# Layer 0's low weight parts by accumulating DMA, with other places for transfers, one routing mask and the recurrence, in a two-layer gated cross-attention and mixture-of-experts kernel

## The chip, the cores and the metric

The kernel runs on one core of one Trainium2 chip. The metric is the device time of one execution in microseconds (us); less is better. The core's engines each run their own queue of instructions and wait for each other through semaphores: TensorE (PE in the profile), VectorE (DVE), ScalarE (ACT), GpSimd (POOL) and SyncE (SP), which here only issues transfers.

## What is computed

`x` has 8 batches of 128 rows and 256 channels, `ctx` the same shape. Each sublayer adds `tanh(gate)` times its output to `x`:

```python
x = x + tanh(g_xattn[0]) * long_convolution(ctx, ctx, layernorm(x), ssm_kernel, D)
x = x + tanh(g_ffn[0])   * moe_64_experts_top6(layernorm(x))      # sigmoid scores, capacity 128
x = x + tanh(g_xattn[1]) * wkv_recurrence(time_decay, time_first, k=layernorm(x), v=ctx)
x = x + tanh(g_ffn[1])   * moe_8_experts_top2(layernorm(x))       # softmax scores
```

The weight products of both expert layers are computed in three terms: each float32 operand is split into a high part (rounded to fp32r) and a low part (what is left), and high*high + high*low + low*high is summed. So every weight needs a `hi` and a `lo` tile in SBUF.

## The kernel before

Everything lives in SBUF, and the order of the work on each engine is written out by hand. There are three stages.

**Convolution** (from the start to about 45 us, its rest to 77 us). 32 units `k`; unit `k` is `conv(k)` on TensorE (banks U, then DN), a product `prod` and a sum `oc` on VectorE (`unit(k)`). The inputs of two units are the outer products `z_of(v)`, v = k // 2, made on GpSimd, three of them (`Z_DVE`) on VectorE by `outer`. The first four windows of taps (`tz`) need `patch`, two VectorE operations each, which reads `tz` and `small`. `o_turn(p)` turns sums back on TensorE, and `add_conv(p)` adds them to `x`. `o_turn(2)` and `o_turn(3)` wait until all 16 sums of the second half are there.

**Layer 0** (steps m = 0 to 3 of 9 groups g each) and **layer 1** (m = 4 to 7 of 7 groups). A step is a pair of batches, 256 rows. All groups are numbered through by `q`; in text, (m, g) is a group. For each `q` TensorE runs `up(q)` (24 matmuls of 128x256 for a full group), then small things, then `down(q - 6)` (12 matmuls; 6 for group 0 of layer 0). In between, ScalarE makes `silu(q)` and `high(q-5)` (tile `hT_hi`), VectorE `act_of(q)` (tile `av`), GpSimd `weigh` (`av` times its gate rows G) and `low(q-5)` (`hT_lo`). `down(0)` also waits for both `add_conv` of the second half.

Routing for step m + 1 runs during step m: `stats` (VectorE), `rstd` (GpSimd), `normed` (ScalarE), `pre` (TensorE turns, ScalarE `turned`, GpSimd `xT_low`), `logits` (TensorE), `exp0` or `exp1`, then on VectorE `sigmoid` (lines 1187 and 1188), `best` and `chosen0`, which ends with the mask `maskb` (line 1214). Then `places` (TensorE counts ranks, line 934), `gating0` (GpSimd), `weights0` (VectorE, `g_tok`), `gT` (TensorE). The tables `FIRST`, `LATER`, `LAYER1` give the group g at which each is placed. In step 0 the convolution's last units (`CONV_AT`) run between the groups.

The recurrence of pair p starts in step p + 2: `stats2`, `rstd2`, `normed2` (tile `xn2`), `kT` (TensorE), `ek_of`, `with_values`, two scans, two reciprocals `inverse(p, 0)` and `inverse(p, 1)` (line 1312, 128x256 each), `divided(p)` (GpSimd), `yT(p)` (TensorE) and `add_y(p)` (line 1324). `stats(n)` of a layer 1 step waits for `add_y`. `add(n)` (line 1264) adds the expert output, and the first `down` of a step waits for the `add` of the step before. Tables `WKV0`, `WKV1`, `WKV1_LAST` give the groups.

**Layer 0's weights** (`w0`, 12,800 columns, 6.5 MB) come as 8 transfers of 800 KB into `w0_raw`, which is the same SBUF as `w0_lo`. They are split in 16 pieces of 800 columns: `high0(m)` on ScalarE copies `w0_raw` to `w0_hi`, then `low0(m)` on GpSimd (m < 12) or `last0(m)` on VectorE (m = 12 to 15) writes `w0_lo = w0_raw - w0_hi` in place. Four `high0` run before `normed(0)`, the rest between layer 0's first groups. `up` and `down` wait for as many low pieces as they read.

Of the kernel before, what the change touches and what calls it, by code (L numbers as in the profile page):

```python
# [24 lines left out]
ZR, PR = 3, 3  # L25
Z_DVE = ((0, 0), (0, 1), (1, 0))
PATCHED = 2
# [17 lines left out]
QN = QS[STEPS]  # L45
# [118 lines left out]

# [26 lines left out]
def build(nc, small_d, x, ctx_t, ctx_rev, conv_pad, w0, w1, taps_d, gate_d, out):  # L193
    es = ExitStack()
    with es:
# [6 lines left out]
        def sem(name):  # L202
            return es.enter_context(nc.semaphore(name))
# [176 lines left out]

        def pieces0(columns):
            return -(-columns // PC0)

        def waits_low0(engine, columns):

            n = pieces0(columns)
            engine.wait_ge(s0_lo, min(n, LOW_POOL))
            if n > LOW_POOL:
                engine.wait_ge(s0_last, n - LOW_POOL)

# [13 lines left out]
        def _(sp):  # L404
# [97 lines left out]
        def _(pool):  # L502
# [111 lines left out]
            def gating1(n):  # L614
# [65 lines left out]
        def _(act):  # L680
# [160 lines left out]
        def _(pe):  # L841
# [192 lines left out]
            for q in range(QN + LAG):  # L1034
                m, g = place(min(q, QN - 1))
                if q < QN:
# [8 lines left out]
                    if m < STEPS - 1:  # L1045
# [24 lines left out]
        def _(dve):  # L1070
# [99 lines left out]
            def add_conv(p):  # L1170
# [166 lines left out]
            for q in range(QN):  # L1337
# [143 lines left out]
```

## Time and profile before

| | |
|---|---|
| median of 3 runs | 353.17 us (353.14 to 353.47) |
| the profiled execution | 353.46 us, its span in the trace 351.4 us |
| TensorE busy | 329.7 us (94%) |
| VectorE, ScalarE, GpSimd busy | 219.8, 167.5, 222.3 us |
| TensorE's share of the chain that ended last | 73% |
| bytes moved | 33.4 MB |

The trace covers one execution. The span is from its first to its last instruction; what lies around it (2.1 us here) isn't seen. A busy share is an average over stages; what holds the end back is read from the waits of the engine that is busiest.

### The profile page before, as it was taken

Reading aid. Unit: us, or ns where it says so; the run is one execution under the profiler, and the core shown is the slowest. Engines: PE = TensorE matmul, PEld = TensorE weight load, DVE = VectorE, ACT = ScalarE, POOL = GpSimd, SP = SyncE. Lnnn points to the kernel's source line nnn. Section 1 sums busy time; section 2 is a strip of 40 time slices with the busy share of each in tenths; the row PEclk is TensorE's granted clock in tenths of the full one; section 3 lists DMA queues with packets and bytes.
Section 4 is the critical chain, followed back from the end, with each engine's and each line's share of the span. In section 5 each row is a group of like instructions: output and inputs, shape, how many; then the busy total and the mean of one; then the engine's idle time right before and its main releaser. Section 6 shows DMA issues by size and latency. Waiting matters only on the chain.

```text
span 351.4 us, 6931 instructions
## 1 busy us (share of the span) xinstructions
PE 329.7 (94%) x2596; PEld 320.6 (91%) x2596; DVE 219.8 (63%) x441; ACT 167.5 (48%) x284; POOL 222.3 (63%) x223
## 2 busy tenths in 40 slices
PE   0999999995999999999999999998989799999996
PEld 0788789995999999999999999998989799999996
DVE  3999997567372656987588663878148733522353
ACT  2460294541256249643776449563775236332222
POOL 3698799993997366927496667987674443324210
PEclk9999999998799999999999999999999999999999
DMA  6996000217333203221246641213021122031200
GB/s 196 374 415 258 0 2 0 86 44 253 114 97 85 62 0 99 63 60 32 72 148 187 209 143 49 62 60 70 11 59 33 60 60 65 17 103 39 53 30 30
DMA packets 25712, 33.38 MB, mean 95 GB/s; under 512 B 3984, under 2 KB 22352, under 8 KB 25680
## 3 DMA queue, kind: packets, MB, share of 16 engines
q1 hardware_dynamic: 25648, 32.93, 30.1%
q8 instruction: 20, 0.33, 0.4%
q14 instruction: 12, 0.10, 0.1%
q10 hardware_dynamic: 32, 0.02, 0.0%
HBM read 31.57 MB, written 1.37 MB: 94 GB/s over the span
## 4 chain that ended last, share of the span: by engine, by line
PE 73%; issue 7%; DVE 7%; POOL 6%; ACT 5%; DMA 1%; SPq 0%; DVEq 0%; ACTq 0%; POOLq 0%
PE U L974 36%; PE DN L1007 21%; PE U L880 3%; PE U L882 3%; PE U L883 3%; PE M L843 3%; POOL hT_lo L575 2%; DMA tz<-in_conv_pad 1%; PE DN L880 1%; PE DN L882 1%; PE DN L883 1%; PE M L927 1%; POOL xT_lo L557 1%; ACT hT_hi L784 1%; DVE sil L1249 1%
## 5 line engine op out<-in xcount | busy, mean ns | idle before, releaser
L974 PE MATMUL U<-xT_hi,w_hi 128*128 128x256 f32 x488 | 128.2, 285 | 0.0
L974 PE MATMUL U<-xT_hi,w_lo 128*128 128x256 f32 x488 | 126.2, 281 | 0.0
L575 POOL TENSOR_TENSOR hT_lo<-av,hT_hi 128x512 fp32r<-128x512 f32 x55 | 75.4, 1371 | 61.9 <-ACT hT_hi L784 61.7
L974 PE MATMUL U<-xT_lo,w_hi 128*128 128x256 f32 x488 | 97.2, 281 | 0.0
L974 PEld LDWEIGHTS U<-xT_hi,w_hi 128*128 128x128 f32 x488 | 92.7, 190 | 0.6
L974 PEld LDWEIGHTS U<-xT_hi,w_lo 128*128 128x128 f32 x488 | 92.7, 190 | 0.2
L974 PEld LDWEIGHTS U<-xT_lo,w_hi 128*128 128x128 f32 x488 | 74.8, 189 | 0.0
L784 ACT ACTIVATE hT_hi<-av 128x512 fp32r<-128x512 f32 x60 | 37.9, 632 | 70.7 <-PE DN L1007 70.5
L1007 PE MATMUL DN<-w_hi,hT_hi 128*128 128x256 f32 (+1 forms) x248 | 65.0, 294 | 2.5 <-DVE xs L1264 2.5
L1249 DVE TENSOR_TENSOR sil<-G,U 128x512 f32<-128x512 f32 x44 | 30.0, 681 | 56.0 <-PE U L974 55.8
L1007 PE MATMUL DN<-w_lo,hT_hi 128*128 128x256 f32 (+1 forms) x248 | 62.4, 284 | 0.0
L1007 PEld LDWEIGHTS DN<-w_hi,hT_hi 128*128 128x128 f32 (+1 forms) x248 | 47.6, 192 | 3.6 <-issue 3.4
L1007 PEld LDWEIGHTS DN<-w_lo,hT_hi 128*128 128x128 f32 (+1 forms) x248 | 47.6, 192 | 0.0
L1007 PE MATMUL DN<-w_hi,hT_lo 128*128 128x256 f32 (+1 forms) x248 | 40.3, 283 | 0.0
L596 POOL TENSOR_TENSOR w_lo<-w_raw,w_hi 128x512 fp32r<-128x512 f32 x21 | 29.1, 1384 | 14.8 <-ACT w_hi L797 14.6
L765 ACT ACTIVATE U<-U 128x512 f32<-128x512 f32 x44 | 25.6, 581 | 21.0 <-PE U L974 20.9
L1252 DVE TENSOR_TENSOR av<-sil,U 128x512 f32<-128x512 f32 x44 | 30.3, 688 | 8.5 <-ACT U L765 4.3
L1007 PEld LDWEIGHTS DN<-w_hi,hT_lo 128*128 128x128 f32 (+1 forms) x248 | 34.5, 192 | 0.0
L395 POOL TENSOR_TENSOR z<-cr 128x512 f32<-128x512 f32 x29 | 30.0, 1058 | 1.7 <-PE U L883 1.6
L1260 DVE TENSOR_TENSOR av<-sil,U 128x512 f32<-128x512 f32 x16 | 11.0, 686 | 25.0 <-PE U L974 15.1
L533 POOL TENSOR_TENSOR w_lo<-w_raw,w_hi 128x800 fp32r<-128x800 f32 x12 | 22.6, 1896 | 0.0
L1137 DVE TENSOR_REDUCE oc<-prod 128x64 f32<-128x512 f32 x32 | 21.4, 675 | 0.0
(145 smaller groups left out, 467.4 us busy)
## 6 DMA issues: line engine op xcount, KB each, us to landing
G<-gate_rows SPq DMA_DIRECT2D x136, 64.0 KB, 2.0
w_raw<-in_w SPq DMA_DIRECT2D x8, 800.0 KB, 14.2
w_raw<-in_w SPq DMA_DIRECT2D x10, 512.0 KB, 3.9
G<-gate_rows SPq DMA_DIRECT2D x16, 128.0 KB, 3.1
xs<-in_x SPq DMA_DIRECT2D x2, 512.0 KB, 5.5
tz<-taps_with_d SPq DMA_DIRECT2D x1, 1024.0 KB, 9.7
ct<-in_ctx_t SPq DMA_DIRECT2D x4, 256.0 KB, 4.9
out_x<-xs SPq DMA_DIRECT2D x8, 128.0 KB, 1.8
```

The source lines that it names most:

```text
L395: engine.tensor_tensor(z[:, t, v % ZR].rearrange("p (g j i) -> p g j i", j=HD, i=HD), rows.unsqueeze(3).to_broadcast(whole), rows.unsqueez ...
L533: pool.tensor_tensor(w0_lo[:, at], w0_raw[:, at], w0_hi[:, at].bitcast(F32), ALU.subtract).then_inc(s0_lo, 1)
L575: pool.tensor_tensor(hT_lo[:, q % 2], av[:, q % AVR], hT_hi[:, q % 2].bitcast(F32), ALU.subtract).then_inc(hT_lo_ok, 1)
L596: pool.tensor_tensor(lo, raw, hi.bitcast(F32), ALU.subtract).then_inc(s1_lo, 1)
L765: act.activation(gate, gate, ACT.Silu).then_inc(sil_ok, 1)
L784: act.activation(hT_hi[:, q % 2].rearrange("p j k -> p (j k)"), av[:, q % AVR].rearrange("p j k -> p (j k)"), ACT.Copy).then_inc(hT_hi_ok, 1)
L880: mm = pe.matmul(bank, tap[:, 0:P], of(z[:, 0, v % ZR]), start=True, stop=True)
L974: mm = pe.matmul(dst, w[:, col + t * step:col + t * step + P], xp[:, n % 2, t, :], start=(i == 0), stop=(i == len(parts) - 1))
L1007: mm = pe.matmul(DN[:, i, 0:C], h[0:rows, q % 2, j, i * P:(i + 1) * P], w[0:rows, at:at + C], start=(g == 0 and k == 0 and (j, w) == parts ...
L1137: dve.tensor_reduce(oc[s][:, t, :, hp * 2 * HD:(hp + 1) * 2 * HD], prod[:, k % PR].rearrange("p (b r i) -> p b r i", b=HB, i=HD), AX.X, AL ...
L1249: dve.tensor_tensor(t, G[:, i % GR].rearrange("p j k -> p (j k)"), value, ALU.mult).then_inc(t_ok, 1)
L1252: dve.tensor_tensor(to, t, gate, ALU.mult).then_inc(av_ok, 1)
```

## The change

Four edits.

1. **Low parts.** The weights are split in 8 pieces of 1,600 columns, as they are transferred. ScalarE writes `w0_hi` and then, from it, `w0_lo = -w0_hi` over the raw weights. GpSimd then issues a DMA that reads the same weights from DRAM again and adds them to `w0_lo` (6.5 MB more is read). The subtractions of GpSimd and VectorE are gone. Five pieces are done by ScalarE before `normed(0)`, three after the first three `silu`. Every piece has a semaphore of its own, so `up` and `down` of step 0 wait for up to 8 of them instead of 2.
2. **Start.** SP issues the first taps and the first context ahead of `small`; `z(0, 0)` and `z(1, 0)` move from VectorE to GpSimd, the first of them ahead of `rstd_q(0)`.
3. **Second mask.** `sigmoid(1)`, `best`, `chosen0(1)` stand at q = 5 ahead of units 30 and 31, and no longer at q = 6.
4. **Recurrence and layer 1's routing.** `inverse(2, 1)` moves from (4, 4) to (4, 6), `inverse(3, 0)` from (5, 4) to (5, 6); pair 2's `divided`, `yT` and `add_y` from (4, 6) to (5, 0), pair 3's `yT` and `add_y` from (6, 0) to (6, 1), each followed by the `stats` that needs it; in steps 5 and 6 `norm` and `logits` stand one group later.

```diff
-Z_DVE = ((0, 0), (0, 1), (1, 0))
+Z_DVE = ((0, 1),)
-LOW0_AT = {0: (3,), 1: (4,), 2: (5,), 3: (6, 7), 4: (8,), 5: (9, 10), 6: (11,)}
+LOW0_AT = {1: (5,), 2: (6,), 3: (7,)}
-LAST0_AT = {7: 12, 8: 13, 9: 14, 10: 15}
-HIGH0_AT = {0: (8, 9), 1: (10, 11), 2: (12, 13), 3: (14, 15)}
+HIGH0_AT = {0: (5,), 1: (6,), 2: (7,)}
-FIRST = {..., "best": 6, "chosen": 6, ...}
+FIRST = {..., "best": None, "chosen": None, ...}
+LAYER1_LATE = {"norm": 3, "logits": 4, "best": 4, "chosen": 4, "places": 5, "weights": 9, "gT": 6}
-WKV1 = {"kT": 0, "values": 1, "scan_b": 1, "scan_a": 2, "inv0": 3, "inv1": 4, "divided": 6, "y": 6, "stats2": 6}
-WKV1_LAST = {"kT": 1, "values": 2, "scan_b": 2, "scan_a": 3, "inv0": 4, "inv1": 6}
-LAST_Y = (NPAIR + 2, 0)
+WKV1 = {"kT": 0, "values": 1, "scan_b": 1, "scan_a": 2, "inv0": 3, "inv1": 6, "stats2": 6}
+WKV1_LAST = {"kT": 1, "values": 2, "scan_b": 2, "scan_a": 3, "inv0": 6, "inv1": 6}
+Y_BEHIND = {(NPAIR + 1, 0): 2, (NPAIR + 2, 1): 3}
...
             x_half(0)
+            windows(0, 2, toep_in[0])
+            sp.dma_start(cr0[:, 0], ctx_rev[:, 0, 0]).then_inc(ctx_in[0], 16)
             sp.dma_start(small[:], small_d).then_inc(small_in, 16)
-            sp.dma_start(cr0[:, 0], ctx_rev[:, 0, 0]).then_inc(ctx_in[0], 16)
-            windows(0, 2, toep_in[0])
...
-            def low0(m):
-                pool.wait_ge(s0_hi, m + 1)
-                at = bass.ds(m * PC0, PC0)
-                pool.tensor_tensor(w0_lo[:, at], w0_raw[:, at], w0_hi[:, at].bitcast(F32),
-                                   ALU.subtract).then_inc(s0_lo, 1)
+            def low0(i):
+                part = slice(i * W0 // L0, (i + 1) * W0 // L0)
+                pool.wait_ge(s0_neg, i + 1)
+                pool.dma_start(w0_lo[:, part], w0[:, part], accum_op=ALU.add).then_inc(s0_lo[i], 16)
...
+            def high0(i):
+                part = slice(i * W0 // L0, (i + 1) * W0 // L0)
+                act.wait_ge(w0_in[i], 16)
+                act.activation(w0_hi[:, part], w0_raw[:, part], ACT.Copy).then_inc(s0_hi, 1)
+                act.wait_ge(s0_hi, i + 1)
+                act.activation(w0_lo[:, part], w0_hi[:, part].bitcast(F32), ACT.Copy, scale=-1.0).then_inc(s0_neg, 1)
...
                 for i, k in enumerate(CONV_AT.get(q, ())):
+                    if q == 5 and i == 0:
+                        sigmoid(1)
+                        best(sc, TOP0, E0, route_at(1) + 2)
+                        chosen0(1)
                     unit(k)
```

Three places in the queues follow. Line numbers of before and of the change differ; the operations have the same names.

**GpSimd, from the end of the convolution's first half to the first split of xT** (`z` is an outer product, `rs` and `nb` are `rstd(0)`). Before:

```order
L395 TENSOR_TENSOR z<-cr 128x512 [waits conv_ps] x2
L533 TENSOR_TENSOR w_lo<-w_raw,w_hi 128x800 [waits s0_hi]
L395 TENSOR_TENSOR z<-cr 128x512 [waits conv_ps] x2
L533 TENSOR_TENSOR w_lo<-w_raw,w_hi 128x800 [waits s0_hi]
L545 TENSOR_TENSOR rs<-ve,nhalf 128x2 [waits var_ok]
L547 TENSOR_TENSOR nb<-negm,rs 128x2 [waits rs_ok]
L395 TENSOR_TENSOR z<-cr 128x512 [waits conv_ps] x2
L557 TENSOR_TENSOR xT_lo<-xT,xT_hi 128x512 [waits xT_hi_ok]
L533 TENSOR_TENSOR w_lo<-w_raw,w_hi 128x800 [waits s0_hi]
```

In the changed kernel:

```order
L526 DMA w_lo<-in_w 128x1600 [waits s0_neg]
L388 TENSOR_TENSOR z<-cr 128x512 [waits conv_ps] x2
L526 DMA w_lo<-in_w 128x1600 [waits s0_neg]
L388 TENSOR_TENSOR z<-cr 128x512 [waits conv_ps] x2
L526 DMA w_lo<-in_w 128x1600 [waits s0_neg]
L537 TENSOR_TENSOR rs<-ve,nhalf 128x2 [waits var_ok]
L539 TENSOR_TENSOR nb<-negm,rs 128x2 [waits rs_ok]
L388 TENSOR_TENSOR z<-cr 128x512 [waits conv_ps] x2
L526 DMA w_lo<-in_w 128x1600 [waits s0_neg]
L549 TENSOR_TENSOR xT_lo<-xT,xT_hi 128x512 [waits xT_hi_ok]
```

Three issues stand ahead of `rs` in place of two subtractions, and a fourth ahead of `xT_lo`.

**VectorE, from act_of(5) to act_of(7)** (`prod` and `oc` are units 30 and 31, `sc` to `maskb` the second mask, `xs` the two `add_conv`). Before:

```order
L1260 TENSOR_TENSOR av<-sil,U 128x512 [waits sil_ok,up_ps]
L1130 TENSOR_TENSOR prod<-DN,qt 128x512 [waits oc_ok,conv_ps]
L1137 TENSOR_REDUCE oc<-prod 128x4x16 [waits prod_ok]
L1130 TENSOR_TENSOR prod<-DN,qt 128x512 [waits oc_ok,conv_ps]
L1137 TENSOR_REDUCE oc<-prod 128x4x16 [waits prod_ok] x2
L1260 TENSOR_TENSOR av<-sil,U 128x512 [waits sil_ok,up_ps]
L1172 SCALAR_TENSOR_TENSOR xs<-DN,gt,xs 128x512 [waits oT_ps] x2
L1187 TENSOR_SCALAR sc<-es 128x2x64 [waits g_ok,exp_ok]
L1188 RECIPROCAL sc<-sc 128x2x64 [waits route]
...
L1214 TENSOR_SCALAR maskb<-left 128x128 [waits route]
```

In the changed kernel:

```order
L1245 TENSOR_TENSOR av<-sil,U 128x512 [waits sil_ok,up_ps]
L1172 TENSOR_SCALAR sc<-es 128x2x64 [waits g_ok,exp_ok]
L1173 RECIPROCAL sc<-sc 128x2x64 [waits route]
...
L1199 TENSOR_SCALAR maskb<-left 128x128 [waits route]
L1121 TENSOR_TENSOR prod<-DN,qt 128x512 [waits oc_ok,conv_ps]
L1128 TENSOR_REDUCE oc<-prod 128x4x16 [waits prod_ok]
L1121 TENSOR_TENSOR prod<-DN,qt 128x512 [waits oc_ok,conv_ps]
L1128 TENSOR_REDUCE oc<-prod 128x4x16 [waits prod_ok] x2
L1245 TENSOR_TENSOR av<-sil,U 128x512 [waits sil_ok,up_ps]
L1163 SCALAR_TENSOR_TENSOR xs<-DN,gt,xs 128x512 [waits oT_ps] x2
```

The whole mask stands between act_of(5) and the products that `o_turn(2)` waits for.

**GpSimd at (5, 0) in the changed kernel** (the `xn` rows are `divided(2)`, the first `rs` and `nb` are `rstd(6)`, the second `rstd2(3)`):

```order
L567 TENSOR_TENSOR hT_lo<-av,hT_hi 128x512 [waits hT_hi_ok]
L580 COPY xn<-ct 128x4 [waits kT_ps]
L582 TENSOR_TENSOR xn<-own_v,ek 128x4x127 [waits wk]
L537 TENSOR_TENSOR rs<-ve,nhalf 128x2 [waits var_ok]
L539 TENSOR_TENSOR nb<-negm,rs 128x2 [waits rs_ok]
L543 TENSOR_TENSOR rs<-ve,nhalf 128x2 [waits var2_ok]
L545 TENSOR_TENSOR nb<-negm,rs 128x2 [waits rs2_ok]
```

Before, the two `xn` rows stood one group earlier, at (4, 6); `rstd2(3)`, on which the next `kT` depends, still stands behind `rstd(6)`, and this one now waits for an `add_y` that comes later.

## Rows read from the trace of the kernel before

**Rows 1.** The page: TensorE's granted clock in 40 slices, tenths of full speed.

```profile
PEclk9999999998799999999999999999999999999999
```

**Rows 2.** Waits of TensorE over the whole span: us in total, times, longest.

```profile
PE U L880 <- DVE z L395: 9.4, 1, 9.4
PE M L934 <- DVE maskb L1214: 3.5, 1, 3.5
PE DN L1007 <- DVE xs L1264: 2.5, 2, 1.4
PE M L843 <- ACT xn L724: 1.3, 1, 1.3
...
PE M L843 <- POOL xn L590: 0.5, 1, 0.5
```

**Rows 3.** Busy time by window; the 0.50 is the granted clock.

```profile
86.00:88.00 2.00, 2.00 (x10) 1.78 (x10) 0.18 (x1) 0.63 (x1) 0.43 (x1) 0.50 1.02 407
```

**Rows 4.** The chain that ended last: start us, us, what.

```profile
85.19 4.43 PE DN L1007 x18
89.62 3.72 PE U L974 x24
...
93.56 1.42 PE DN L1007 x12
...
97.11 2.83 PE U L974 x24
```

**Rows 5.** Timeline, VectorE: start us, us, operation [idle before].

```profile
75.32 1.27 DVE L1137 TENSOR_REDUCE oc<-prod 128x64 f32<-128x512 f32 x2
...
79.47 2.07 DVE L1187 TENSOR_SCALAR sc<-es 128x128 f32<-128x128 f32 x1
```

**Rows 6.** Timeline of TensorE, ScalarE and GpSimd around the second mask.

```profile
77.35 1.04 PE L843 MATMUL DN<-ident,oc 128*128 128x128 f32 x8
84.74 0.24 PE L934 MATMUL M<-maskb,tri 128*128 128x64 bf16 x1 [3.53 <-DVE maskb L1214]
...
72.07 0.28 ACT L742 ACTIVATE es<-M 128x128 f32<-128x128 f32 x1 [0.30 <-PE M L927]
...
79.55 1.90 POOL L533 TENSOR_TENSOR w_lo<-w_raw,w_hi 128x800 fp32r<-128x800 f32 x1
```

**Rows 7.** Timeline behind it: ScalarE, GpSimd, VectorE.

```profile
86.86 0.63 ACT L784 ACTIVATE hT_hi<-av 128x512 fp32r<-128x512 f32 x1 [6.42 <-PE DN L1007]
...
88.81 2.51 POOL L566 TENSOR_TENSOR av<-av,G 128x512 f32<-128x512 f32 x2
...
92.27 0.29 DVE L1230 SCALAR_TENSOR_TENSOR g_tok<-M,msc 128x128 f32<-128x128 f32 x1 [6.09 <-issue]
```

**Rows 8.** Timeline of the start: VectorE.

```profile
8.07 0.61 DVE L1102 SCALAR_TENSOR_TENSOR tz<-anti,small,tz 128x128 f32<-128x128 f32 x2 [0.90 <-DMA tz<-in_conv_pad]
...
10.28 1.84 DVE L1102 SCALAR_TENSOR_TENSOR tz<-anti,small,tz 128x128 f32<-128x128 f32 x2 [0.25 <-DMA tz<-in_conv_pad]
```

**Rows 9.** Timeline of GpSimd and ScalarE ahead of layer 0.

```profile
40.25 0.69 POOL L545 TENSOR_TENSOR rs<-ve,nhalf 128x2 f32<-128x2 f32 x1 [1.12 <-DVE negm L1168]
...
21.43 3.17 ACT L694 ACTIVATE w_hi<-w_raw 128x800 fp32r<-128x800 f32 x4
41.25 1.09 ACT L724 ACTIVATE xn<-xs,nb,rs 128x256 f32<-128x256 f32 x2 [16.66 <-POOL nb L547]
```

**Rows 10.** The eight transfers of w0, from issue to landing.

```profile
DMA to landing us min/median/max: 10.6/14.2/20.0
```

**Rows 11.** Timeline of steps 4 and 5: VectorE, ScalarE, TensorE.

```profile
236.47 1.75 DVE L1312 RECIPROCAL ek<-ek 128x256 f32<-128x256 f32 x1
...
242.52 0.75 DVE L1324 SCALAR_TENSOR_TENSOR xs<-M,gt,xs 128x512 f32<-128x512 f32 x1 [0.91 <-PE M L843]
...
248.19 1.09 ACT L732 ACTIVATE xn<-xs,nb,rs 128x256 f32<-128x256 f32 x2 [3.64 <-POOL nb L553]
...
249.50 0.60 PE L843 MATMUL M<-ident,xn 128*128 128x128 f32 x4
```

More of the change, by code:

```diff
@@ L353, in build @@
         setup_dve, setup_act = sem("setup_dve"), sem("setup_act")
-        s0_hi, s0_lo, s0_last = sem("s0_hi"), sem("s0_lo"), sem("s0_last")
+        s0_hi, s0_neg = sem("s0_hi"), sem("s0_neg")
+        s0_lo = [sem(f"s0_lo{i}") for i in range(L0)]
         s1_hi, s1_lo = sem("s1_hi"), sem("s1_lo")
@@ L379, in build @@
         block = es.enter_context(nc.Block())
-        def pieces0(columns):
-            return -(-columns // PC0)
         def waits_low0(engine, columns):
[L386 to L389, printed above, removed]
+            for i in range(-(-columns * L0 // W0)):
+                engine.wait_ge(s0_lo[i], 16)
         def outer(engine, v, t, signal):
@@ L621, in gating1 @@
                                    ALU.mult).then_inc(g_ok, 1)
+            z_of(0)
             rstd_q(0)
@@ L628, in _ @@
             rstd_q(3)
-            for v in range(3, 10):
+            for v in range(3, 9):
                 z_of(v)
             low0(0)
+            z_of(9)
+            low0(1)
             z_of(10)
-            low0(1)
+            low0(2)
             rstd(0)
             z_of(11)
+            low0(3)
             xT_low(0)
-            low0(2)
             z_of(12)
+            low0(4)
             for q in range(QN):
@@ L643, in _ @@
                 p, at, rec = m - 2, routing(m), recurrence(m)
-                if (m, g) == LAST_Y:
-                    divided(NPAIR - 1)
-                if 0 < m < STEPS - 1 and g == at["stats"]:
+                if m > NPAIR and g == 0 and m - 3 < NPAIR:
+                    divided(m - 3)
+                if 0 < m <= NPAIR and g == at["stats"] or (m, g) in Y_BEHIND:
                     rstd(m + 1)
-                if 0 <= p < NPAIR - 1 and g == rec["divided"]:
+                if 0 <= p < 2 and g == rec["divided"]:
                     divided(p)
@@ L715, in _ @@
                 q_turned(b)
-            for m in range(4):
-                high0(m)
+            for i in range(5):
+                high0(i)
             def normed(n):
@@ L1053, in _ @@
                             gT(m + 1)
-                if (m, g) == LAST_Y:
-                    yT(NPAIR - 1)
+                if (m, g) in Y_BEHIND:
+                    yT(Y_BEHIND[m, g])
                 for k in CONV_AT.get(q, ()):
@@ L1064, in _ @@
                     down(q - LAG)
-                if q < QN and 0 <= p < NPAIR - 1 and g == QS[m + 1] - QS[m] - 1:
+                if q < QN and 0 <= p < 2 and g == QS[m + 1] - QS[m] - 1:
                     yT(p)
@@ L1112, in _ @@
             patch(0)
-            dve.wait_ge(ctx_in[0], 16)
-            outer(dve, 0, 0, z_dve)
             dve.wait_ge(ctx_in[1], 16)
@@ L1117, in _ @@
             patch(1)
-            outer(dve, 1, 0, z_dve)
             stats_q(1)
@@ L1362, in _ @@
                         weights0(n)
-                    if m > 0 and g == at["stats"] and (m, g) != LAST_Y:
+                    if 0 < m <= NPAIR and g == at["stats"]:
                         stats(n)
                 act_of(q)
-                if (m, g) == LAST_Y:
-                    add_y(NPAIR - 1)
+                if (m, g) in Y_BEHIND:
+                    add_y(Y_BEHIND[m, g])
                     stats(n)
                 for i, k in enumerate(CONV_AT.get(q, ())):
+                    if q == 5 and i == 0:
+                        sigmoid(1)
+                        best(sc, TOP0, E0, route_at(1) + 2)
+                        chosen0(1)
                     unit(k)
@@ L1399, in _ @@
                         inverse(p, 1)
-                    if p < NPAIR - 1 and g == rec["y"]:
+                    if p < 2 and g == rec["y"]:
                         add_y(p)
```

22 lines of the change are left out of this document (2 added, 20 removed).

## The prediction

> **What bounds the kernel now.** I read the waits of TensorE first, because 94% of the span is its work and the matmuls are not changed. The reader is to see that it waits seldom: 9.4 us at the start, then 3.5 us for the second mask, two waits of 2.5 us together for `add`, 1.3 for `xn` and 0.5 for `divided` [rows 2]. Second, the granted clock: it is low in one place only, behind the wait for the mask [rows 1]; two microseconds of it stand at 0.50, the lower level of 1.2 GHz [rows 3]. The waits of at most 1.4 us [rows 2] have no such place behind them [rows 1]. Third, the chain, for the price of that clock: the 18 matmuls of `down(0)` and `down(1)` took 4.43 us, where 12 take 1.42 at 2.4 GHz, so 18 should take 2.13; `up(8)` took 3.72 where a full `up` takes 2.83 [rows 4]. The low clock cost 2.30 + 0.89 = 3.2 us. So an edit pays only if it shortens one of these waits or saves this clock. ScalarE and GpSimd are not what most waits are for.
>
> **Low parts.** Gone are 12 subtractions of GpSimd at 1.9 us [rows 6] and four of VectorE. TensorE waits for none of them, so their removal is worth nothing directly. New is ScalarE's negation. Four copies of 800 columns took 3.17 us [rows 9], so 1,600 columns cost 1.6, a piece 3.2 with its negation, and five pieces 16. They start at 21.4 and end near 37.7; `normed(0)` ran at 41.25 behind 16.66 us of idleness [rows 9]. Hidden, with 3.5 us to spare. The three later pieces take 3.2 us each, under the 4 us and more that a group of layer 0 takes beside the convolution.
>
> The accumulating DMA is shown by no row, in two respects. Its landing: the nearest rows are the plain transfers of the same 800 KB, 10.6 to 20.0 us with eight in flight [rows 10]. Piece 0 is issued at about 31 and first read at 45.7 (14.7 us), the others have 20 us and more. Below, I take nothing away from the plain one; above, 20.0 would stop `up(0)` for 5.3 us. I take the median 14.2, hidden, since the eight plain transfers are over soon after the first issue. Its issue on GpSimd, p per piece: from 0 to the 1.9 us of the subtraction that it replaces [rows 6], likely 1. Ahead of `rstd(0)` three issues replace two subtractions, which were followed by 1.12 us of idleness [rows 9]: 3p may be 2 x 1.9 + 1.1 = 4.9, so up to p = 1.6 nothing is late; at 1.9 it costs 0.9. I take nothing.
>
> More semaphores in front of `up` and `down` of step 0 (some 60 more waits in all): TensorE's queue may run ahead of them. Bounds 0 and 60 x 0.03 = 2 us; I take 0, as the matmuls behind a `down` with three waits follow each other without a gap in the chain [rows 4].
>
> **Start.** VectorE's `patch` began at 8.07, `conv(0)` at 9.4 [rows 2, 8]; between them lay 0.6 us of patch and VectorE's outer product, 0.7 us. If GpSimd makes this one meanwhile, 0.7 is won. But two patches took 0.61 us while GpSimd was in small operations and 1.84 while it made outer products [rows 8]. A clash costs up to 1.2, so the edit is worth between +0.7 and -0.5. `small`, which a patch also needs, now stands behind as many bytes as the taps did. I take 0.
>
> The Trainium skill (SBUF — State Buffer, Who interferes with whom) says that a VectorE operation with two SBUF inputs and a GpSimd one that reads SBUF take a shared port pair in turn, each for its whole instruction. By that rule the start gains nothing; by the first reading it would gain 0.7, and the total would be 345.8. By that rule, the trace agrees (1.84 against 0.61).
>
> **Second mask.** Before, VectorE's first mask operation started at 79.47 and took 2.07 us beside GpSimd's subtraction, and `maskb` was read at 84.74, 3.2 us after its end [rows 5, 6]. Now the chain can begin when `es` is ready, 72.07 + 0.28 = 72.35 [rows 6]. GpSimd has no subtraction then; I price the first operation by one of VectorE's of the same size, 0.29 [rows 7]. The mask is there at 72.35 + 0.29 + 3.2 = 75.9. But units 30 and 31 now stand behind it: five operations of 0.6 each (the last two took 1.27 together, ending at 76.6 [rows 5]), 3.0 us, so until 78.9. `o_turn(2)` waits for them. It ran at 77.35, right behind the last matmuls of `up(6)`, which end at 77.5 [rows 6]. So the wait does not vanish: 1.4 us of it stand ahead of `o_turn(2)`. The wait for the mask, 3.5, is gone: `places` at 84.7 - 3.5 + 1.4 = 82.6. A wait of 1.4 left the clock alone elsewhere, so the 18 matmuls take 2.13 and `up(8)` 2.83, until 87.6.
>
> What is late next is `gT`. From `high(2)` (after `down(0)`) over `low(2)`, two `weigh` and `gating0` to `g_tok` lie 86.86 to 92.56, 5.7 us [rows 7], all behind each other on GpSimd. `down(0)` now ends at 83.4, so `gT` can run at 83.5 + 5.7 + 0.1 = 89.3, a new wait of 1.7. Before it ran at 89.62 + 3.72 = 93.3 [rows 4]. Gain: **4.0 us** (3.5 + 3.2 - 1.4 - 1.7, rounded up with the rest of the place).
>
> **Recurrence.** Relative to `down(4, 0)`. (a) `add(3)` came late because `inverse(2, 1)`, 1.75 us, stood ahead [rows 11]; moved, the 1.1 us wait (2.5 less 1.4 [rows 2]) goes: +1.1. (b) `yT(2)` at (5, 0) now stands behind `divided(2)` of the same group, as `yT(3)` did, which waited 0.5 [rows 2]: -0.5. (c) `kT(3)` ran at 249.50, its `xn2` was ready at 249.28 [rows 11], only 0.2 of slack. The path from `add_y(2)` to `xn2` was 242.52 to 249.28, 6.8 us; `stats2(3)`, 1.5 of it, now lies earlier: 5.3. But `yT(2)` now starts one `up` later. From the end of `down(4, 0)`: up 2.85, wait 0.5, turn 0.45, path 5.3 makes 9.1; TensorE reaches `kT(3)` after 2.85 + 0.95 + 1.42 + 2.83 = 8.05. A new wait: -1.1. It comes because `rstd2(3)` stands behind `rstd(6)` on GpSimd. (d) `pre(6)` one group (4.25 us) later: its wait of 1.34 goes. (e) `inverse(3, 0)` out of the way of `add(4)`: the 1.4 goes; both inverses then have a whole group. (f) `yT(3)` one group later: its 0.5 goes. Sum 1.1 - 0.5 - 1.1 + 1.3 + 1.4 + 0.5 = **2.7 us**. Bounds: 4.3 if (b) and (c) cost nothing, 1.7 if layer 1's softmax, now in the same group as its logits, makes one `act_of` late by 1.
>
> **Sum.** 4.0 + 2.7 = 6.7 against the profiled execution's 353.46 (span 351.4): 346.8. The median of the runs is 0.3 lower: **346.5 us**.
>
> **Rivals.** *The mask's wait only moves.* If `o_turn(2)` waits for over 1.4 us (`es` later, or another clash of 1.8 us as in rows 5), it nears 3.5 and the clock falls there. The middle then gives 4.0 - 1.8 - up to 2 = 0.2 to 2: 348.5 to 350.3. For it: VectorE's first operation did take 2.07 once. Against: nothing of GpSimd's is due at 72.4. Chance 0.15.
>
> *The new waits don't come* (gates, `yT`, `kT`): up to 1.7 + 1.6 more, 343.2 to 345. Against: each is worked out from a fixed order on GpSimd. Chance 0.12.
>
> *Slower: GpSimd is held by its DMA issues.* Place: the three ahead of `rstd(0)`. Over p = 1.6 each us costs 3; at p = 2.8 TensorE waits 3.5 us at `pre(0)`, the clock falls (3.2 more), and the 6.7 are used up; p = 4 gives 346.5 + 7.2 + 3.2 = 357. A landing over 22 us does the same at `up(0)`. For it: no row prices either. Against: it is half as much again as the longest operation that it replaces. Chance 0.10 for slower, 0.06 for a part of it (349 to 352).
>
> The Trainium skill (SBUF — State Buffer, A bandwidth-pool intuition that's wrong) gives 0.62 us for a GpSimd-issued DMA alone and 3.1 us beside a VectorE copy in a two-port mode. By the second the sum would be an estimate of 346.5 + 3 x 1.5 = 351; at 31 to 40 us VectorE reads PSUM and reduces, so no row here shows such a copy there.
>
> **How the numbers follow.** The forecast as told has 0.57 and its own range 345 to 348.5 (start +-0.6, waits of PE 0 to 1.5, bounds of the recurrence). With the two neighbours at 343.5 and 350.5 the range of 343.5 to 351 holds about 8 in 10 and more. A measurement here can tell 0.2%, 0.7 us. Faster 0.87, same 0.03, slower 0.10.
>
> **What would show it.** TensorE's waits: 9.4 at the start within 0.6; about 1.4 at `o_turn` (for `oc`), none for `maskb`; 1.7 at the first `gT`; the clock full from 80 to 96; in steps 4 and 5 two waits of 0.5 (`xn` of `divided`) and 1.1 (`xn2`), none for `xs`. GpSimd idle in stretches at 58 to 68. The forecast is wrong if TensorE waits ahead of `pre(0)` or `up(0)`, or if its clock falls anywhere behind 20 us.

## The result

| | median (runs) | ratio to before, 95% interval |
|---|---|---|
| before | 353.25 us (353.14 to 353.47, 4 runs) | |
| changed | 351.2 us (350.21, 350.9, 351.51, 352.04) | 0.994, 0.9912 to 0.9968 |

Faster by 0.6%, 2.05 us, where 6.7 were forecast. 351.2 is above the range of 343.5 to 351.0. The profiled execution of the changed kernel took 350.21 us (span 348.5), the fastest of the four. One execution of e9 (663.1 us) and one of the kernel before (372.62 us) lie far above all others of their kernel and are left out of the ratios below.

### The profile page after: what moved, and what is told of

It is laid out like the page before. It is cut to its first block, busy times and chain, and to the rows that moved or that the text cites. A ratio compares the mean times of both kernels' runs of the same rounds, so it can differ in the third digit from the quotient of the medians.

```text
span 348.5 us, 6957 instructions
## 1 busy us (share of the span) xinstructions
PE 326.9 (94%) x2596; PEld 317.6 (91%) x2596; DVE 216.7 (62%) x435; ACT 178.8 (51%) x284; POOL 207.6 (60%) x221
## 4 chain that ended last, share of the span: by engine, by line
PE 70%; DVE 9%; issue 8%; DMA 4%; POOL 4%; ACT 3%; SPq 1%; DVEq 0%; ACTq 0%; POOLq 0%
PE U L968 37%; PE DN L1001 22%; PE U L874 3%; PE U L876 2%; PE M L837 2%; PE U L877 2%; DMA gate_rows<-gts 2%; POOL av L558 2%; DVE oc L1128 2%; DMA small<-in_small 1%; PE M L921 1%; DVE prod L1121 1%; DVE bst L1149 1%; DVE sa L1282 1%; DVE sil L1234 1%
## 5 line engine op out<-in xcount | busy, mean ns | idle before, releaser
L1001 PE MATMUL DN<-w_hi,hT_hi 128*128 128x256 f32 (+1 forms) x248 | 64.0, 291 | 1.2 <-DVE xs L1249 1.2
L1001 PE MATMUL DN<-w_lo,hT_hi 128*128 128x256 f32 (+1 forms) x248 | 61.5, 281 | 0.0
L1001 PEld LDWEIGHTS DN<-w_hi,hT_hi 128*128 128x128 f32 (+1 forms) x248 | 46.8, 189 | 2.3 <-issue 2.0
L1001 PEld LDWEIGHTS DN<-w_lo,hT_hi 128*128 128x128 f32 (+1 forms) x248 | 46.7, 188 | 0.0
L388 POOL TENSOR_TENSOR z<-cr 128x512 f32<-128x512 f32 x31 | 33.0, 1134 | 7.9 <-DMA cr<-in_ctx_rev 5.4
L874 PE MATMUL U<-z,tz 128*128 128x256 f32 x40 | 11.3, 408 | 9.5 <-DVE tz L1096 9.5
```

The source lines that it names most:

```text
L388: engine.tensor_tensor(z[:, t, v % ZR].rearrange("p (g j i) -> p g j i", j=HD, i=HD), rows.unsqueeze(3).to_broadcast(whole), rows.unsqueez ...
L874: mm = pe.matmul(bank, tap[:, 0:P], of(z[:, 0, v % ZR]), start=True, stop=True)
L1001: mm = pe.matmul(DN[:, i, 0:C], h[0:rows, q % 2, j, i * P:(i + 1) * P], w[0:rows, at:at + C], start=(g == 0 and k == 0 and (j, w) == parts ...
```

## The profile after

First the clock of the page, then TensorE's waits (us in total, times, longest). They answer to [rows 1, 2].

```profile
PEclk9999999999999999999999999999999999999999
```

```profile
PE U L874 <- DVE tz L1096: 9.5, 1, 9.5
PE DN L837 <- DVE oc L1128: 3.0, 1, 3.0
PE M L837 <- ACT xn L730: 1.8, 2, 1.3
PE M L837 <- DVE g_tok L1215: 1.5, 1, 1.5
PE DN L1001 <- DVE xs L1249: 1.2, 1, 1.2
PE DN L874 <- DVE prod L1121: 0.9, 1, 0.9
PE M L837 <- POOL xn L582: 0.6, 1, 0.6
```

The wait for `maskb` is gone, and so is the low clock of [rows 1, 3]. But a wait of 3.0 for `oc` stands ahead of `o_turn(2)`, where 1.4 was forecast, and one of 1.2 for `add(4)` is left, where none was. The others stand within 0.2 us of the forecast: 9.5 at the start, 1.55 for `g_tok` (1.7), 0.56 for `divided` (0.5), 1.30 for `xn2` (1.1).

The timeline around the second mask (start us, us, operation, idle before), which answers to [rows 5, 6]; the first piece is VectorE, then GpSimd, ScalarE and TensorE:

```profile
72.86 0.54 DVE L1172 TENSOR_SCALAR sc<-es 128x128 f32<-128x128 f32 x1 [0.46 <-ACT es L740]
...
76.61 1.30 DVE L1199 TENSOR_SCALAR maskb<-left 128x128 bf16<-128x128 f32 x1
77.84 0.68 DVE L1121 TENSOR_TENSOR prod<-DN,qt 128x512 f32<-128x512 f32 x1
...
79.63 1.26 DVE L1128 TENSOR_REDUCE oc<-prod 128x64 f32<-128x512 f32 x2
...
72.05 1.27 POOL L558 TENSOR_TENSOR av<-av,G 128x512 f32<-128x512 f32 x1 [1.66 <-DMA G<-gate_rows]
...
75.29 2.54 POOL L558 TENSOR_TENSOR av<-av,G 128x512 f32<-128x512 f32 x2
86.74 1.29 POOL L567 TENSOR_TENSOR hT_lo<-av,hT_hi 128x512 fp32r<-128x512 f32 x1 [8.90 <-ACT hT_hi L782]
...
72.55 0.28 ACT L740 ACTIVATE es<-M 128x128 f32<-128x128 f32 x1 [0.30 <-PE M L921]
...
80.95 1.09 PE L837 MATMUL DN<-ident,oc 128*128 128x128 f32 x8 [2.96 <-DVE oc L1128]
...
84.71 0.20 PE L928 MATMUL M<-maskb,tri 128*128 128x64 bf16 x1
```

`maskb` took 1.30 us and ended (77.91) when GpSimd's two `weigh` ended (75.29 + 2.54 = 77.83). The two units behind it took the 3.0 us forecast. And GpSimd, with no subtraction left, is idle from 77.8 to 86.7: the place where the mask stood before (79.5) has become free. `places` runs at 84.71, as before (84.74).

The low parts, ScalarE and GpSimd, then the group of the accumulating DMAs (KB each, median us to landing) and, for all eight, the time of an issue in ns and that to landing in us:

```profile
22.03 1.56 ACT L690 ACTIVATE w_hi<-w_raw 128x1600 fp32r<-128x1600 f32 x1
23.62 1.54 ACT L692 ACTIVATE w_lo<-w_hi 128x1600 fp32r<-128x1600 f32 x1
...
41.89 1.09 ACT L722 ACTIVATE xn<-xs,nb,rs 128x256 f32<-128x256 f32 x2 [4.75 <-POOL nb L539]
...
36.78 1.52 POOL L526 DMA_DIRECT2D w_lo<-in_w  x1
40.87 0.71 POOL L537 TENSOR_TENSOR rs<-ve,nhalf 128x2 f32<-128x2 f32 x1 [2.58 <-DVE negm L1159]
```

```profile
w_lo<-in_w POOLq DMA_DIRECT2D x8, 800.0 KB, 9.1
```

```profile
L526 POOL DMA_DIRECT2D w_lo<-in_w x8: 862/917/1519, 31.4 to 60.5; - x8
...
DMA to landing us min/median/max: 7.0/9.1/10.4
```

An issue held GpSimd for 0.86 to 1.52 us, a landing took 7.0 to 10.4: both inside the bounds of the prediction, and TensorE waits for neither, 4.75 and 2.58 us of idleness standing ahead of `normed(0)` and `rstd(0)`. But something smaller waits for these DMAs. The gates of step 0 are stored to DRAM near 61 us and read back as the rows G that `weigh` multiplies by. SyncE waited 6.3 us for that store, in the kernel before 1.5; over all the traces it is 1.5 in the two without accumulating DMAs and 6.2 to 7.1 in the twelve with them. So `weigh(1)` begins only at 72.05, behind 1.66 us of waiting for G, where it began at 70.90 before.

Step 5, VectorE, GpSimd and TensorE (before: 1.23 and 1.22 us for the two scans, 0.17 for `sc`):

```profile
261.98 2.20 DVE L1282 TENSOR_TENSOR_SCAN sa<-dcz,ev 128x516 f32<-128x516 f32 x1
264.21 1.59 DVE L1305 TENSOR_TENSOR own_v<-own_v,sa 128x512 f32<-128x512 f32 x1
...
268.39 1.26 DVE L1181 TENSOR_TENSOR sc<-es,rden 128x16 f32<-128x16 f32 x1
...
272.94 0.74 DVE L1249 SCALAR_TENSOR_TENSOR xs<-DN,gt,xs 128x512 f32<-128x512 f32 x1
...
263.05 2.21 POOL L567 TENSOR_TENSOR hT_lo<-av,hT_hi 128x512 fp32r<-128x512 f32 x1
...
268.33 1.29 POOL L567 TENSOR_TENSOR hT_lo<-av,hT_hi 128x512 fp32r<-128x512 f32 x1 [3.07 <-ACT hT_hi L782]
...
273.83 0.36 PE L1001 MATMUL DN<-w_hi,hT_hi 128*128 128x256 f32 x1 [1.23 <-DVE xs L1249]
```

Against the trace of before, TensorE is 0.6 us later at its wait near 44 (44.55), at `gT(1)` 1.5 earlier (91.82 against 89.62 + 3.72 = 93.34 [rows 4]), at the wait near 170 1.1 earlier (170.34 against 171.43), and at the end of the span 2.9 (348.5 against 351.4). So the part up to step 2 gave 1.1, the part behind it 1.8. These two executions are 3.25 us apart in their own times, the medians 2.05; the bullet on the clock below says what part of such a gap is explained.

## The experiments

TensorE's matmuls are the same in every kernel, and nothing of the computation is left out. Ratios are to the kernel before, timed on the same chip. Not all kernels ran on the same chip, so the gain of one kernel over another is taken from the two ratios, times 353.5 us.

| | kernel | median us | ratio, 95% interval |
|---|---|---|---|
| e1 | before + low parts | 350.93 | 0.9919 (0.9904 to 0.9934) |
| e2 | before + recurrence | 351.76 | 0.9951 (0.9934 to 0.9968) |
| e3 | changed, mask back at block 6 | 348.83 | 0.9865 (0.9848 to 0.9883) |
| e4 | changed, start back | 351.2 | 0.9918 (0.9889 to 0.9948) |
| e5 | changed, two `weigh` behind the mask | 349.96 | 0.9896 (0.9875 to 0.9917) |
| e6 | changed, mask behind units 30, 31 | 347.73 | 0.9831 (0.9799 to 0.9863) |
| e7 | e3 + `gating0(1)` first | 347.16 | 0.9825 (0.9804 to 0.9847) |
| e8 | e3 + `rstd2(3)` first | 345.75 | 0.9779 (0.9762 to 0.9796) |
| e9 | e3 + `numerator(3)` later | 347.46 | 0.9817 (0.9799 to 0.9834) |
| e10 | e3 + e7 + e8 | 344.4 | 0.9732 (0.9715 to 0.9749) |
| e11 | e10 with the mask as in e6 | 344.4 | 0.9734 (0.9716 to 0.9753) |
| e12 | e11 + `add_conv` first | 343.93 | 0.9715 (0.9691 to 0.9739) |

### One part of the change at a time (e1 to e4)

e1 is the kernel before with the hunks of the low parts alone, e2 with those of the recurrence and of layer 1's routing alone.

> The kernel before with the low parts by accumulating DMA alone (start, mask and recurrence as before). Theory A: GpSimd's last subtraction, 1.90 us at 79.55, was what stretched VectorE's first mask operation to 2.07; with it gone that operation takes about 0.3 to 0.5, TensorE's wait for maskb falls from 3.5 to about 1.7 with the mask where it was, and the clock stays full there. About 2 to 4 us less than before, 349.2 to 351.2. Rival B (the working of the prediction): the low parts are hidden and worth nothing by themselves, 353.2 with the wait for maskb still 3 or more.

> The kernel before with the new places of layer 1's recurrence and routing alone. The prediction: 2.7 us less, 350.5, no wait for add(4). Theory from the trace of the changed kernel: the 1.4 us wait for add(4) stays (1.2), so about 1.8 less, 351.4, with TensorE's waits 0.5 for divided, 1.3 for xn2 and 1.2 for xs at the last of them.

e3 is the changed kernel with the mask where it was; e4 has the start of before: `Z_DVE = ((0, 0), (0, 1), (1, 0))`, the order of `ctx`, taps and `small`, and VectorE's outer products with it.

```diff
-FIRST = {..., "best": None, "chosen": None, ...}
+FIRST = {..., "best": 6, "chosen": 6, ...}
-                    if q == 5 and i == 0:
-                        sigmoid(1)
-                        best(sc, TOP0, E0, route_at(1) + 2)
-                        chosen0(1)
```

> The changed kernel with the second mask back behind add_conv(2) and add_conv(3), at block 6. Theory A: GpSimd idles from 77.8 to 86 in the changed kernel, so there the mask costs no clash; o_turn(2) has no wait (before 0), maskb a wait of 1.4 to 2.0, places at 82.5 to 83.5 instead of 84.7: about 1.5 us less than the changed kernel, 349.7. Rival B (the earlier mask is what pays): without it the wait for maskb is back at 3.5 with its low clock, 353 or more.

> The changed kernel with the start as before: ctx ahead of the first taps, VectorE making the outer products (0,0) and (1,0). Theory A: the new start costs 0.6 us (TensorE is that much later at its wait near 44, 44.55 against 43.95), so 350.6 against 351.2. Rival B: the start is worth nothing either way, since stage 0 is bound by VectorE's units behind it: 351.2.

e1, 2.9 us faster with nothing but the low parts. Its second mask, VectorE and TensorE, stands at the place of [rows 5, 6]:

```profile
80.09 0.21 DVE L1173 TENSOR_SCALAR sc<-es 128x128 f32<-128x128 f32 x1
...
83.50 0.20 PE L926 MATMUL M<-maskb,tri 128*128 128x64 bf16 x1 [1.67 <-DVE maskb L1200]
```

0.21 us instead of 2.07, a wait of 1.67 instead of 3.53, and the clock at full rate to the end of the span in this execution. Counted from TensorE's wait near 44 us, e1 is 0.1 us ahead of the kernel before where the wait for the mask begins, 2.8 ahead at the wait near 170, and gains nothing behind it. So the gain lies at the mask, though e1 takes all the subtractions out and not this one alone. Theory A held, in its size too; B, my own working, is out. e3 shows the same: `maskb` is waited for 1.78, `gT(1)` runs at 90.74, earlier than in the changed kernel (91.82).

```profile
83.47 0.20 PE L928 MATMUL M<-maskb,tri 128*128 128x64 bf16 x1 [1.78 <-DVE maskb L1199]
...
90.74 0.41 PE L837 MATMUL M<-ident,g_tok 128*64 128x128 f32 x2 [1.54 <-DVE g_tok L1215]
```

So to move the mask, the edit that the prediction gave most to, costs: 0.994 against 0.9865, 2.6 us (the two intervals taken together, 1.5 to 3.8). Between the two profiled executions, both at full clock and within 0.02 us of each other at 44.6, it is 1.1 us (348.5 against 347.4). A part of the difference is the clock, as told below.

The parts add up: 0.9919 x 0.9951 = 0.9871, and e3, which has both and the new start, 0.9865. The start is left with nothing that can be seen: e4 is not told apart from the changed kernel, whose interval it overlaps, but the two intervals together would hide 1.4 us. Over the profiled executions of ten kernels with the new start the first convolution begins at 8.87 to 9.54 us (mean 9.17), over four with the old one at 8.89 to 9.44 (9.20). e2 gave 1.7 by its ratio, not 2.7, and TensorE waits 1.13 for `add(4)` in it.

### What the earlier mask waits for, and what waits for it (e5, e6)

```diff
+                if q == TURNED_AT:
+                    pool.wait_ge(mask_ok, 2)
                 for k in WEIGHED_AT.get(q, ()):
                     weigh(k)
```

> The changed kernel, in which GpSimd starts the two weigh of block 6 (2.54 us) only when the second mask is written, so nothing of GpSimd's lies beside VectorE's maskb. Theory A: the two took a port in turn, and that is what maskb's 1.30 us were: maskb takes 0.23, units 30 and 31 end 1.07 earlier, TensorE's wait ahead of o_turn(2) is 1.9 instead of 2.96, the clock holds in every run; 350.1 or a little less. Rival B: the form of the operation (it writes bf16) costs 1.3 at this place, or the wait is for something else: the wait stays at 3.0 and the time at 351.

VectorE, GpSimd and TensorE of e5:

```profile
71.61 1.27 DVE L1174 TENSOR_SCALAR sc<-es 128x128 f32<-128x128 f32 x1 [0.46 <-ACT es L742]
...
76.09 0.23 DVE L1201 TENSOR_SCALAR maskb<-left 128x128 bf16<-128x128 f32 x1
...
71.53 1.27 POOL L558 TENSOR_TENSOR av<-av,G 128x512 f32<-128x512 f32 x1 [2.37 <-DMA G<-gate_rows]
...
76.40 2.49 POOL L558 TENSOR_TENSOR av<-av,G 128x512 f32<-128x512 f32 x2 [1.58 <-DVE maskb L1201]
...
79.35 1.09 PE L839 MATMUL DN<-ident,oc 128*128 128x128 f32 x8 [2.61 <-DVE oc L1130]
```

With GpSimd still, `maskb` takes 0.23 us: the 1.07 were the clash, and B is out. The wait is 2.61 and not 1.9, because here another operation of the chain, `sc`, fell beside `weigh(1)` and took 1.27, ending with it. The Trainium skill (SBUF — State Buffer, Who interferes with whom) says that a `tensor_scalar` in a two-port mode and a GpSimd operation take the shared port pair for a whole instruction each, and the later one waits; the trace agrees, twice: `maskb` 1.30 beside GpSimd and 0.23 alone, `sc` 1.27 and 0.21 (e1). No run here shows the mode that the two ran in. And in this execution the clock fell behind the 2.61 (windows of 2 us; the third number from the end is the granted clock, 0.50 being its lower level, 1.2 GHz), which "the clock holds" missed:

```profile
80.00:82.00 2.00, 2.00 (x14) 2.00 (x12) 1.41 (x2) 0.00 (x0) 0.00 (x0) 0.59 0.42 136
82.00:84.00 2.00, 2.00 (x12) 2.00 (x12) 0.00 (x0) 0.60 (x1) 0.00 (x0) 0.55 0.77 177
```

Over the changed kernel e5 gains 1.6 us, but the two intervals overlap.

e6 takes the four lines of the mask out from ahead of unit 30 and puts them behind unit 31.

```diff
                     unit(k)
+                    if q == 5 and i == 1:
+                        sigmoid(1)
+                        best(sc, TOP0, E0, route_at(1) + 2)
+                        chosen0(1)
```

> The changed kernel with the second mask still at block 5, but behind units 30 and 31 and not ahead of them. Theory A: what the earlier mask costs is only that units 30 and 31, which o_turn(2) waits for, stand behind it. Here o_turn(2) runs at 77.9 with no wait, the mask is done near 80.1, add_conv near 82, and down(0) waits 0.5 or less; the middle is 1.3 us better than with the mask back at block 6 (348.8): 347.5. Rival B: the wait only moves again, to down(0) for add_conv, with 1.5 us or more: 348.8 or above.

```profile
82.97 0.36 PE L1001 MATMUL DN<-w_hi,hT_hi 64*128 64x256 f32 x1 [1.52 <-DVE xs L1163]
```

`o_turn(2)` has no wait now, and the time is 3.9 us below that of the changed kernel. That is the time of theory A, but B was right on the wait: 1.52 at `down(0)` for `add_conv`, since the mask ended at 80.9 (4.1 us from its first operation to its last, of which `sc` took 0.73) and not at 80.1. Against e3 the gain is 1.2, with overlapping intervals.

### The waits that the change brought (e7, e8, e9)

e7 puts GpSimd's `gating0(1)` ahead of `low(2)` and the two `weigh` in block 7 (and leaves it out behind them):

```diff
+                if q == TURNED_AT + 1:
+                    gating0(1)
                 if q >= LAG - 1:
                     low(q - (LAG - 1))
```

e8 puts the call of `rstd2(3)` ahead of `rstd(6)` in group (5, 0):

```diff
+                if m > 1 and g == 0 and m - 2 == NPAIR - 1:
+                    rstd2(m - 2)
                 if 0 < m <= NPAIR and g == at["stats"] or (m, g) in Y_BEHIND:
                     rstd(m + 1)
-                if m > 1 and g == 0 and m - 2 == NPAIR - 1:
-                    rstd2(m - 2)
```

> The kernel with the mask back at block 6 and, in addition, GpSimd's gating0(1) ahead of low(2) and the two weigh of block 7. Theory A: gT(1) waits 1.54 only because gating0(1) stands behind them on GpSimd's queue; msc is then there at 84.5, the wait is gone and nothing else waits for it: 348.8 less 1.5 makes 347.3. Rival B: gates of the next step or hT_lo(2) are then late, and another wait of 1 us or more comes in blocks 7 to 12: 348.5.

> The kernel with the mask back at block 6 and, in addition, rstd2(3) ahead of rstd(6) on GpSimd in group (5, 0). Theory A (the prediction's step c): kT(3) waits 1.3 because rstd2(3) stands behind rstd(6), which waits for yT(2) and add_y(2). Now xn2 is there by 245, the wait is gone: 348.8 less 1.3 makes 347.5. Rival B: the 1.3 come back at the next wait, pre(6) or down(5, 0), since VectorE is what is late there: 348.8, with the wait for add(4) at 2.3 or more.

e9 gives `numerator` a place of its own, group 6 in step 5:

```diff
+WKV1_LAST = {..., "scan_a": 3, "numer": 6, "inv0": 6, ...}
                         scan_values(p)
-                        numerator(p)
+                    if g == rec["numer"]:
+                        numerator(p)
```

> The kernel with the mask back at block 6 (rstd2(3) where the changed kernel has it) and, in addition, VectorE's numerator(3), 1.60 us, in group (5, 6) and not (5, 3). Theory A: add(4) is 1.2 us late because VectorE works without a pause from the first scan on, each step begun late, and any 1.2 us taken off it ahead of add(4) end TensorE's wait at down(5, 0): 348.8 less 1.2 makes 347.6. Rival B: add(4) hangs on the softmax behind the logits of the same group, which begins when the logits are there; then taking the numerator away changes nothing: 348.8 with the wait still 1.2.

e7: the wait for `g_tok` is gone, 1.4 us, its interval just clear of e3's. e8: 3.0 us, more than twice what A said and the opposite of B. With `xn2` there in time, the wait of 1.32 went, and the wait of 1.23 for `add(4)` went too, 2.55 together. VectorE and GpSimd of e8 show why:

```profile
252.70 1.23 DVE L1282 TENSOR_TENSOR_SCAN sb_<-dcz,ek 128x516 f32<-128x516 f32 x1
...
256.87 1.22 DVE L1282 TENSOR_TENSOR_SCAN sa<-dcz,ev 128x516 f32<-128x516 f32 x1
...
262.73 0.17 DVE L1181 TENSOR_TENSOR sc<-es,rden 128x16 f32<-128x16 f32 x1
...
266.51 0.74 DVE L1249 SCALAR_TENSOR_TENSOR xs<-DN,gt,xs 128x512 f32<-128x512 f32 x1
...
263.04 1.29 POOL L567 TENSOR_TENSOR hT_lo<-av,hT_hi 128x512 fp32r<-128x512 f32 x1 [2.17 <-ACT hT_hi L782]
```

The scans take 1.23 and 1.22 again (1.80 and 2.19 in e3), `sc` 0.17 (1.27). The recurrence begins 3.5 us sooner (`sb_` at 252.70, in e3 at 256.17) and its operations fall elsewhere beside GpSimd's. e9 leaves the late `xn2` and takes 1.60 us of work away from VectorE ahead of `add(4)`: 1.7 us, and no wait for `add(4)`, although `sc` still took 1.27. A held, B is out: the queue of VectorE, not the softmax's start, is what made `add(4)` late. The work moved was itself stretched; it now takes 0.69:

```profile
264.74 1.27 DVE L1181 TENSOR_TENSOR sc<-es,rden 128x16 f32<-128x16 f32 x1
...
269.49 0.74 DVE L1249 SCALAR_TENSOR_TENSOR xs<-DN,gt,xs 128x512 f32<-128x512 f32 x1
...
271.84 0.69 DVE L1305 TENSOR_TENSOR own_v<-own_v,sa 128x512 f32<-128x512 f32 x1
```

### Together (e10, e11, e12)

e12 is e11 with `add_conv(2)` and `add_conv(3)` ahead of `act_of(6)`:

```diff
+                if q == TURNED_AT:
+                    add_conv(2)
+                    add_conv(3)
                 act_of(q)
```

> The mask back at block 6, gating0(1) first in block 7, rstd2(3) ahead of rstd(6). If the parts add up: 345.75 less the 1.5 of gT makes 344.2, with TensorE's waits 9.2 at the start, 0.9, 1.7 for maskb, 0.5 twice. If they overlap, 345.5.

> As the one before, but with the mask at block 5 behind units 30 and 31. If the place of the mask still matters by what it did alone (347.7 against 348.8): 343.1 to 344, with a wait of 1.5 at down(0) for add_conv in place of the 1.7 for maskb. Rival: 1.5 against 1.7 is all that is left of it, 344.0.

> As the one before, with add_conv(2) and add_conv(3) ahead of act_of(6) on VectorE. down(0) waits for add_conv, behind which the 0.6 us of act_of(6) no longer stand: its wait 0.9 instead of 1.5, 0.6 us less than the one before. Rival: act_of(6) is then 1.4 later, and up(8) or high(6) waits for it: no gain.

e10 came as the sum of its parts says: 344.4. e11 is no better. It waits 1.22 at `down(0)`, and 0.85 for `hT_lo` at 96.88, which e10 does not. e12's wait at `down(0)` is 0.97, and its interval overlaps e11's, so of 0.6 us nothing is shown. All three are some 9.5 us below the kernel before and 7 below the changed one; they keep the low parts, the start and the recurrence of the change and differ from it in three or four places of a queue.

## Why the prediction was wrong

- **Low parts, nothing.** Wrong in worth, right in cost. The negations (3.1 us a piece with the copy, 3.2 forecast), the issues and the landings stop TensorE nowhere, as told. The step that failed is "TensorE waits for none of them, so their removal is worth nothing directly". The subtraction at 79.55 [rows 6] held up no one by its result; it held up VectorE beside it [rows 5], and through it the mask. The prediction had seen this clash and booked its removal under the mask's new place. It goes with the mask where it was: 2.9 us (e1). The estimate of 351 put the time of a whole DMA, 3.1 us, in the place of an issue; the longest issue took 1.52. What the DMAs do to others (the store of the gates, 6.3 us for 1.5) was no term of the sum.
- **More semaphores, nothing.** Right: from its wait near 44 to the end of the matmuls ahead of `o_turn(2)` TensorE took 33.4 us in both kernels (44.55 to 77.99, 43.95 to 77.35). The 0.03 us per wait of the upper bound stands in no row and no run shows it.
- **Second mask, +4.0.** The step that failed is "GpSimd has no subtraction then". It looked at what leaves GpSimd's queue and not at what moves up in it. GpSimd before:

```profile
72.13 3.72 POOL L533 TENSOR_TENSOR w_lo<-w_raw,w_hi 128x800 fp32r<-128x800 f32 x2
...
77.06 2.52 POOL L566 TENSOR_TENSOR av<-av,G 128x512 f32<-128x512 f32 x2
```

  The two subtractions are gone, so the two `weigh` behind them began at 75.29 and lay on `maskb`; `weigh(1)`, later for the reason told above, lay on `sc`. The mask ended at 77.91, not at 75.9: 0.5 because it started at 72.86, 0.25 for `sc`, 1.07 for `maskb`, the rest between operations. TensorE was itself 0.5 later, so `o_turn(2)` waited 2.96 and not 1.4. Measured against the mask left alone, the move cost 2.6 us. With the 2.9 of the low parts the middle is worth some 0.3, where 4.0 were forecast. The rival "the mask's wait only moves" had this mechanism, another clash, at a chance of 0.15, and "nothing of GpSimd's is due at 72.4" against it.
- **The clock.** "A wait of 1.4 left the clock alone elsewhere" was no ground for a saving of 3.2. In the profiled execution the clock held behind 2.96 us. Behind the same wait it fell in e4 (3.69) and e5 (2.61), and from the end of that wait to `gT(1)` TensorE took 12.39 and 12.40 us there, where the changed kernel took 10.87: 1.5 us. Two of the changed kernel's four runs show a mean clock of 0.995 (351.51 and 352.04), two of 1.0 (350.21 and 350.9). That the first two lost it at this wait is likely, but no trace of them shows it. Behind the mask's old place the same low clock cost nothing, as e8 shows:

```profile
86.00:88.00 2.00, 2.00 (x12) 2.00 (x11) 0.00 (x0) 0.63 (x1) 2.00 (x3) 0.50 0.97 356
```

```profile
90.33 0.41 PE L837 MATMUL M<-ident,g_tok 128*64 128x128 f32 x2
```

  From `places` to `gT(1)` e3 needs 7.27 us at full clock with a wait of 1.54 for `g_tok`; e8 and e9 need 7.27 and 7.25 at the low clock without that wait. GpSimd's chain to `g_tok` sets the time, and the matmuls at the low clock only fill the wait. Where `g_tok` is early (e7, e10) the low clock does cost: 7.14 us in e10 against 5.69 in e7. So the mask's move also took the risk of a low clock to a place where it costs 1.5 us, and this can explain a part of the gap between the 1.1 us of the traces and the 2.6 of the ratios.
- **`gT`, 1.7.** Right: 1.55, and it is GpSimd's order (e7).
- **Start, nothing.** Right, within what the runs tell.
- **Recurrence, +2.7.** (a), (b), (c), (d) and (f) came as told: no wait at `add(3)`, 0.56 at `yT(2)`, 1.30 at `kT(3)`, none at `pre(6)` or `yT(3)`. (e) is the step that failed: the 1.4 did not go, 1.23 stayed. `inverse(3, 0)` was out of the way, but the scans took 0.6 and 1.0 longer, `sc` 1.1 longer, and the softmax now followed its logits in one group. The prediction knew of (c), and took it as 1.1; it cost 3.0 (e8), since the late `xn2` made VectorE late for `add(4)` as well.
- **The sum.** The four terms of the middle make 3.5 + 3.2 - 1.4 - 1.7 = 3.6; the prediction booked 4.0. In place of its 4.0 + 2.7 stand 2.9 - 2.6 + 1.7 = 2.0, against 2.05 measured. The 2.6 is the changed kernel less e3, so this sum had to close; what it tests is that the low parts and the recurrence add up (0.9871 against e3's 0.9865).

Still open is why the clock falls behind a wait of 1.69 in one execution (e9) and holds behind 2.96 in another. How much of each median is due to the low clock was not measured.

## What to carry to other kernels

An operation that no one waits for can still be on the path, through the engine whose operations it stretches. When such a clash is found, price its removal where the operation stands now, before moving the operation that suffered; and at the new place list all that the other engine will do there once its queue has moved up, not only the kind of work that is going away. Ask what a low clock would hold up before pricing it: where another engine's chain ends later anyway, it costs nothing. A small wait that an edit adds is priced with the queue behind the late result: here 1.3 us of it were worth 3.0.

## What the runs showed of the hardware

- Beside GpSimd's 128x512 operations VectorE's take longer. Short ones end with GpSimd's: 128x128 `maskb` 1.30 us for 0.23, a 128x16 `sc` 1.27 for 0.17. Long ones run on behind it: a scan 2.20 for 1.22, a 128x512 `own_v` 1.60 for 0.69. GpSimd's are stretched in turn: the `hT_lo` at 263.05, which began beside that scan, took 2.21 for 1.29.
- An accumulating DMA of 800 KB, issued by GpSimd: 0.86 to 1.52 us of the engine, 7.0 to 10.4 us to landing. While eight of them were issued between 31 and 61 us, a small store to DRAM issued at 61.87 was waited for 6.3 us, in the kernel before 1.5.
- TensorE's clock. In 14 profiled executions, one of each kernel, it fell behind a wait near 80 in seven and held in seven. It held behind waits of up to 2.96 us and fell behind 1.69 (e9), 1.77 (e10) and 1.78 (e8). e10, where 0.50 is the lower level:

```profile
84.00:86.00 2.00, 2.00 (x11) 2.00 (x11) 0.00 (x0) 0.35 (x1) 1.57 (x2) 0.50 1.01 400
```

  From the first convolution to the wait near 44 the seven that fell took 34.2 to 34.98 us, the seven that held 35.01 to 35.63. The difference lies in the first pairs of matmuls, which take 1.06 us each and then 0.59, from 12.4 us on in e10 and from behind 14.5 in e11 and e12, while the granted clock reads 1.00 throughout. In all 14 the executions with the shorter time lost the clock near 80. This split was read off afterwards and is tested by no run: its two sides come within 0.03 us of each other (e4 and the changed kernel), and three that held (e6, e11, e12) had no wait over 1.52 us there. No run here shows the reason.
